# First projections in the setup, first expert weights ahead of the last scatters, last scatters one a unit

**Profile.** One profiled execution on the slowest core, in us unless ns is written; L12 is line 12 of the kernel. 1 busy time (PEld: TensorE's weight loads), 2 busy tenths in 40 slices (PEclk: granted clock), 3 DMA queues, 4 the chain that ended last, 5 costly groups with the idle time before them and its releaser, 6 DMA issues.

```text
span 1927.4 us, 29815 instructions
## 1 busy us (share of the span) xinstructions
PE 1846.1 (96%) x9758; PEld 1154.0 (60%) x9759; DVE 1092.0 (57%) x2232; ACT 859.7 (45%) x1576; POOL 815.1 (42%) x963
## 2 busy tenths in 40 slices
PE   5799999999999999999999879999999999999996
PEld 2344444444444444444444358888888888888885
DVE  4688888888988888988889612223111211111111
ACT  2466667666666666667666621111111111111110
POOL 2223323332254533256324635445675444545452
PEclk8999999999999999999999989999999999999998
DMA  3413222221322222132222156556886565656552
GB/s 90 77 55 97 87 78 89 94 89 62 100 81 82 80 93 88 65 98 88 76 77 82 24 180 164 144 132 135 138 152 168 134 152 136 150 144 144 151 139 25
DMA packets 197483, 204.27 MB, mean 106 GB/s; under 512 B 49960, under 2 KB 156448, under 8 KB 197344
## 3 DMA queue, kind: packets, MB, share of 16 engines
q1 hardware_dynamic: 165184, 164.74, 27.9%
q0 software_dynamic: 31360, 37.38, 12.7%
q10 hardware_dynamic: 800, 0.39, 0.1%
HBM read 115.37 MB, written 35.82 MB: 78 GB/s over the span
## 4 chain that ended last, share of the span: by engine, by line
PE 86%; DMA 3%; DVE 2%; ACT 2%; SPq 2%; issue 2%; POOL 2%; ACTq 0%; DVEq 0%; POOLq 0%
PE s L659 25%; PE s L499 21%; PE pv L672 13%; PE misc L499 12%; PE pv L499 11%; PE s L649 2%; SPq L1666 1%; DMA stacks<-parts 1%; PE misc L530 1%; DVE mx L1281 1%; POOL slots_scratch L1493 1%; PE misc L559 1%; PE misc L549 1%; ACT qk L822 1%; DMA out<-prob,meta 1%
## 5 line engine op out<-in xcount | busy, mean ns | idle before, releaser
L890 ACT ACTIVATE prob<-s 128x512 f32<-128x512 f32 x1024 | 598.4, 598 | 350.5 <-PE s L499 347.2
L1281 DVE TENSOR_REDUCE mx<-s 128x1 f32<-128x512 f32 x1024 | 673.8, 679 | 132.6 <-PE s L499 125.7
L499 PE MATMUL s<-stacks 101*128 101x512 bf16 (+1 forms) x2048 | 604.4, 384 | 38.0 <-DMA stacks<-parts 21.6
L659 PE MATMUL s<-xin,wup 128*128 128x256 f32 x2272 | 508.1, 381 | 5.7 <-DMA wup<-in_L_ffn_wp 5.7
L659 PEld LDWEIGHTS s<-xin,wup 128*128 128x128 f32 x2272 | 432.9, 191 | 67.0 <-issue 8.0
L499 PEld LDWEIGHTS s<-stacks 101*128 101x128 bf16 (+1 forms) x2048 | 172.8, 98 | 385.7 <-DVE mx L1281 196.1
L1531 POOL DMA_INDIRECT out<-prob,meta x142 | 225.9, 1591 | 344.7 <-DVE prob L1296 237.4
L922 ACT ACTIVATE xc<-s 128x512 f32<-128x512 f32 x142 | 84.8, 597 | 535.8 <-PE s L659 535.8
L1289 DVE TENSOR_TENSOR qk<-xc,s 128x512 f32<-128x512 f32 x142 | 97.5, 687 | 375.7 <-PE s L659 372.9
L499 PE MATMUL pv<-prob,vau 128*32 128x512 f32 x2048 | 274.1, 607 | 4.3 <-DVE o_turned L1255 2.2
L672 PE MATMUL pv<-wos,qk 128*128 x1136 | 258.4, 380 | 0.9 <-DVE qk L1289 0.9
(11 more groups left out here) (176 smaller groups left out, 1303.6 us busy)
## 6 DMA issues: line engine op xcount, KB each, us to landing
stacks<-parts SPq DMA_DIRECT2D x762, 64.0 KB
wup<-in_L_ffn_wg SPq DMA_DIRECT2D x71, 512.0 KB, 4.7
wup<-in_L_ffn_wp SPq DMA_DIRECT2D x71, 512.0 KB, 5.8
xin<-in_L_attn_x SPq DMA_DIRECT2D x16, 512.0 KB, 4.2
xres<-in_L_attn_x SPq DMA_DIRECT2D x16, 512.0 KB, 4.5
xn_scratch<-xn SPq DMA_DIRECT2D x16, 512.0 KB, 3.3
out<-xres SPq DMA_DIRECT2D x16, 512.0 KB, 4.2
wos<-in_L_ffn_wo SPq DMA_DIRECT2D x16, 256.0 KB, 2.8
```

Source lines behind the costliest of these rows:

```text
L499: return nc.tensor.matmul(o, l, r, start=start, stop=stop)
L659: last = nc.tensor.matmul(o[half][:, part * TILE:(part + 1) * TILE], wup[:, r % RING, which, k, (2 * half + part) * P:(2 * half + part + 1 ...
L890: nc.scalar.activation(prob[:, t % 2, u % GH, :], s2[:, u % 2, :], ACT.Exp).then_inc(exp_done, 1)
L1281: nc.vector.tensor_reduce(mx[:, g % 2, s % TT, s // TT:s // TT + 1], s1[:, s1_bank(g * STEP + s), :], AX_X, ALU.max)\
```

**Starting point.**

| what | value |
|---|---|
| profiled execution | 1929.13 us, span 1927.4 us |
| TensorE busy, granted clock | 1846.1 us (96%), 0.986 |
| VectorE, ScalarE, GpSimd busy | 1092.0, 859.7, 815.1 us |
| first scores of batch 0, of batch 1 in the chain of waits | 30.56 us, 93.08 us |
| last row maximum of the attention in that chain | 1090.48 us |
| scatters | 128, 1003 ns each |
| TensorE waits for the experts' first weights | 5.7 us |

**Task.**

```python
x = x + attention(layernorm(x))    # x: 16 x 512 x 256, 16 heads of 16, two score entries masked
x = x + ffn(layernorm(x))
# ffn: 8 experts, 256 -> 512 -> 256, relu(x wg) * (x wp) then wo;
# gates: 3 rounds of Sinkhorn over the 512 tokens of a batch and the 8 experts,
# the best 2 of 8 experts for each token, their gates normalized to one
```

**Patch.** The second half of the first batch's query and key projections and its value projections get negative places, so that they run in the setup, and are emptied there by ScalarE and VectorE. Two of the six DMAs that place the first keys move from ScalarE's queue to SyncE's. The clearing of rwT moves to the start of GpSimd's work. In SyncE's first_loads the weights of the first four tiles come before the wait for the scatters and before the slot lists. In the last two batches GpSimd may issue a scatter at every unit instead of every second one.

```diff
--- before.py
+++ after.py
@@ -90,6 +90,11 @@
 def placed(b, who, places):
+    if (b, who) == (0, "cur") and len(places) == 4:
+        return tuple(p - UNITS_A_BATCH for p in places)
     return tuple(p + LATE for p in places) if (b, who) == (BATCHES + 1, "routed") else places
@@ -122,7 +127,7 @@
         at = UNITS_A_BATCH * b
         for _, _, evac, who, places in MISC:
             if evac == "dve" and present(b, who):
-                work[at + placed(b, who, places)[-1] + 1] += 0.62
+                work[max(0, at + placed(b, who, places)[-1] + 1)] += 0.62
         if present(b, "cur"):
             for s in range(UNITS_A_BATCH):
                 work[at + s] += 0.62
@@ -189,7 +194,7 @@
             for b in range(BATCHES + 2) for name, arg, evac, who, places in MISC if present(b, who)]
     jobs += [(u, u, (name, it, n), ROUTE_EVACS[name])
              for u, steps in ROUTE_AT["pe"].items() for n, name, it in steps]
-    place, full, busy_to = {}, [0, 0], [-1, -1]
+    place, full, busy_to = {}, [0, 0], [-UNITS_A_BATCH - 1] * 2
     for first, last, key, evac in sorted(jobs, key=lambda j: j[:2]):
         bank = 0 if busy_to[0] <= busy_to[1] else 1
         assert first > busy_to[bank], (key, first, busy_to)
@@ -755,7 +760,17 @@
             for e in range(KT):
                 last = nc.tensor.transpose(s1[:, 0, e * NE:(e + 1) * NE], rw[:, e * P:(e + 1) * P], ident[0:NE, 0:NE])
             last.then_inc(w_turned, 1)
+            def first_projections(names):
+                for u in range(-UNITS, 0):
+                    for name, arg, _, who, places in MISC:
+                        places = placed(0, who, places)
+                        if name in names and u in places:
+                            job(0, name, arg, places.index(u), len(places))
+            pe.wait_ge(w_copied, 8)
+            first_projections(("q_proj", "k_proj"))
             pe.wait_ge(w_copied, 13)
+            first_projections(("v_proj",))
             pe.wait_ge(route_const, 3)
             for b in range(BODIES):
                 body(b)
@@ -833,7 +848,7 @@
             copy(rwT[:, :, 0:NE], s1[:, 0, 0:KT * NE].rearrange("p (k n) -> p k n", k=KT)).then_inc(w_copied, 1)
             act.wait_ge(q_split, 6)
-            for c in range(PAIRS):
+            for c in range(PAIRS - 2):
                 act.dma_start(kst[c * D:(c + 1) * D, 0:GH, :], parts[0:64, 0, 1, K_PART[c], :])\
                     .then_inc(stack_placed[0], 16)
@@ -955,6 +970,9 @@
                                 job(at, name, arg)
                         early(u)
+            for u in range(-UNITS, 0):
+                for name, arg, of in to_empty.get(u, ()):
+                    job(of, name, arg)
             for b in range(BODIES):
                 body(b)
@@ -1430,6 +1451,7 @@
             pool.wait_ge(ident_set, 2)
             nc.gpsimd.tensor_copy(identb[:, :], ident[:, :]).then_inc(ident_set, 1)
             nc.gpsimd.memset(edge[:, :, :], 0.0).then_inc(edge_set, 1)
+            nc.gpsimd.memset(rwT[:, :, :], 0.0).then_inc(rw_cleared, 1)
             pool.wait_ge(edge_set, 1)
             nc.gpsimd.memset(edge[:, K_LAST, N - 1:N], 1.0).then_inc(edge_set, 1)
             nc.gpsimd.memset(edge[:, K_FIRST, 0:1], 1.0).then_inc(edge_set, 1)
@@ -1580,11 +1602,10 @@
                         split_qk(b + 1, 0, qk)
                     for n, _, _ in ROUTE_AT["pool"].get(UNITS * b + at, ()):
                         begin_scatter(n)
-                    if at % (4 if b < ROUTED_EARLY else 2 if b < B else 1) == 0 and UNITS * b + at < MOE_UNIT:
+                    if at % (4 if b < ROUTED_EARLY else 1) == 0 and UNITS * b + at < MOE_UNIT:
                         scatter_some(1)
                     early(UNITS * b + at)
-            nc.gpsimd.memset(rwT[:, :, :], 0.0).then_inc(rw_cleared, 1)
             nc.gpsimd.memset(ones[:, :], 1.0).then_inc(route_const, 1)
             nc.gpsimd.memset(zrow[:, :], 0.0).then_inc(route_const, 1)
             pool.wait_ge(route_const, 2)
@@ -1702,11 +1723,11 @@
             def first_loads():
                 sp.wait_ge(table_set, 1)
+                for r in range(RING):
+                    load_up(r, r)
                 sp.wait_ge(entry_placed, 16 * slots_before(LAST_GROUP))
                 for r in range(METAS):
                     load_meta(r, r)
-                for r in range(RING):
-                    load_up(r, r)
             def pads():
@@ -1769,6 +1790,10 @@
             for c in range(PAIRS):
                 sp.dma_start(qst[c * D:(c + 1) * D, 0:GH, :], parts[0:64, 0, 0, Q_PART[c], :]).then_inc(stack_placed[0], 16)
+            sp.wait_ge(q_split, 6)
+            for c in range(PAIRS - 2, PAIRS):
+                sp.dma_start(kst[c * D:(c + 1) * D, 0:GH, :], parts[0:64, 0, 1, K_PART[c], :]).then_inc(stack_placed[0], 16)
             for b in range(B + 1):
                 body(b)
```

**Outcome.** The kernel needs nearly the same time, 0.24% less.

The changed kernel takes 1923.79 us (median; 1920.86 to 1925.32). The ratio to the kernel before, timed beside it at 1928.65 us, is 0.9976, with a 95% interval of 0.9966 to 0.9986. It is faster by 4.9 us where 11 us were forecast. The profiled execution took 1924.15 us (span 1922.4 us).

The account below looks back on a forecast made before the run. The kernel was taken to run batch by batch and tile by tile, so time won at two joints, fill (4 to 5 us) and handover (6 to 7 us), carries to the end: 1928.6 less about 11 gives 1918 us, range 1911 to 1924.

Parts of the forecast that it names:

- The fill: Stretch before and through the first batch's scores: projections and two evacuations leave its first 32 units; gain 4 to 5 us.
- The handover: Passage from attention to the experts: earlier weights and scatters start the experts near 1122 us, 6 to 7 us gained.
- the first 32 units would shrink to VectorE's pace: First batch: some 26 us falls to about 22 us, leaving 32 row maxima of 0.6 us and the next layer norm.
- a start of the scores at 29 to 30 us: First batch: scores, which waited until 30.3 us for their keys, were expected to start at 29 to 30 us.
- an earlier load of weights: Handover: 4 MB of expert weights load from about 1095 us; before, they landed at 1129.5 us.
- scatters that end near 1095 us: Handover: GpSimd's scatters, which ran to 1111.3 us before, were expected to end near 1095 us.
- slot lists queued behind 4 MB: Handover: slot lists wait behind the weights until some 1117 us, gathers behind them, so experts start near 1122 us.
- the late maxima: Last batch: GpSimd falls behind, third group's maxima come perhaps 3 us late; counted as inside the handover's estimate.
- The strongest way to end slower: Last batch stalled 8 us by GpSimd's lag, gathers held to about 1140 us: 1934 us; slower by over 0.2%: 0.05.

**Why the prediction was right in direction and wrong in size.**

**Main cause.** The kernel is faster because the first batch's remaining projections left the units of that batch. With the fill's parts alone (these projections in the setup, two key DMAs on SyncE's queue, the earlier clearing of rwT) it was by the medians 6.2 us faster in one session (ratio 0.9965, 0.9951 to 0.9978) and 5.4 us in another (0.9971, 0.9960 to 0.9982). That the projections carry this, and not the other two, is read from the traces; the three were not timed apart. The handover's two parts, weights ahead of the slot lists and one scatter a unit, win nothing: alone they gave a ratio of 1.0006 (0.9997 to 1.0015), and with them the kernel was 3.1 us slower than without them, side by side.

**The fill: 4 to 5 us forecast, about 6 us measured.** The forecast said that the first 32 units would shrink to VectorE's pace. They did: in the changed kernel VectorE is busy for 10.00 of the 10 us from 40 to 50 us, and its 0.60 us maxima are the chain. The forecast also gave a start of the scores at 29 to 30 us, and they started there in only three of the six traces with the changed fill: at 29.07, 29.28 and 29.30 us, and at 30.47, 30.58 and 30.75 us in the others, against 30.56 and 31.46 us in the two traces with the old fill. What decided was the value products ahead of them: they waited 2.2 to 2.7 us for ScalarE's evacuation and then took 3.69 us where the granted clock from 20 to 30 us was 1.00, and 5.38 us where it was 0.83. In the first pair of traces 2.4 us were won by the turn of the second batch's input, at unit 36 (56.8 us against 59.2 us), and 4.6 us by the second batch's start. The last step has a reason of its own: the wait for the second batch's keys, 8.2 us before, was 5.9 us after. But it was also 5.9 us with the handover alone changed, so it varies on its own; the two sessions' medians carry the 6 us, not one trace.

**The handover: 6 to 7 us forecast, none measured. This is the step that failed.** The forecast put it together from an earlier load of weights and scatters that end near 1095 us, held against slot lists queued behind 4 MB, and let the late maxima, "perhaps 3 us", vanish inside the estimate. (Its own times, 1129.7 us less 1122 us, make 7.7 us.) The scatters did end early, at 1088.6 us. Two things went otherwise.

First, TensorE's wait for the third group's maxima was 8.2 us, and it did not vanish. GpSimd takes 1.26 us a scatter; units of about 1.04 us hand it one each. With 26 scatters ahead of the third group's split (its rounding into three bf16 parts on GpSimd) instead of 13, the split came 11.6 us late: 13 more scatters are 16.4 us, and the 1.40 and 3.46 us for which GpSimd had stood idle ahead of its last two splits took up only 4.9 us of that. Behind the split the slack was 3.4 us, the lateness less the wait. The forecast's 3 us would be some 13 scatters at the 0.22 us by which a scatter is longer than a unit; it counted too few. TensorE then stood still inside the attention, and all that follows in its order moved along: SyncE reaches the first loads only behind the last group's maxima, so the weights were asked for at 1103.5 us, not at 1095 us. With a scatter at every second unit again, and nothing else put back, the wait was gone from the trace and the weights were asked for at 1090.4 us.

Second, the new order does not remove the wait at the experts' start; it changes what is waited for. The forecast had the lists landing near 1117 us, and the first landed at 1117.25 us; but the rows behind them took 4.72 us to land with the weights still coming in. They came at 1124.2 us and the products began at 1126.4 us, against 1122 us in a forecast that had not taken the fill's gain off. With a scatter at every second unit again and the weights still ahead of the lists, TensorE waited 8.1 us for the rows, about as long as it waits for rows and weights together with both parts put back (2.8 and 5.5 us), because the last scatter needed 8.18 us to land among the weights, and lists and rows come behind it.

The traces before and after add up by the time at which the second tile's input is turned, 1136.30 us before and 1131.26 us after. Behind it both run alike: 791.1 us to the end in each. TensorE reached the first transpose of the experts 2.3 us later (1120.7 us against 1118.4 us), that is 8.5 us lost in the last batch less 6.2 us of the fill; it then waited 3.7 us instead of 8.8 us; the last values took 0.5 us less and the first 16 products 1.7 us less. So 2.3 - 5.1 - 0.5 - 1.7 = -5.0 us. The last batch lost more (8.5 us) than the earlier loads brought (5.1, 0.5 and 1.7 us). The traces of the whole change and of the fill alone, taken side by side, show the same: the first products started 4.6 us later with the whole change, took 2.3 us less, and left the second tile 2.3 us late.

That 1923.79 us still lies inside the forecast's 1911 to 1924 us says nothing for the handover: the fill alone, forecast about 1 us too small, brought the gain.

**The strongest way to end slower** was a last batch stalled by 8 us, with the rows held to about 1140 us. The stall came at 8.2 us. The rows came at 1124.2 us, so the total did not follow.

**What the queue does.** With the weights' eight DMAs ahead of it in SyncE's queue, a list's DMA landed 6.84 us after its issue; with lists first, 1.8 us. The Trainium skill's page "DMA: Bandwidth & Descriptors", section "Queues, rings and completion order", says that each DMA engine takes the descriptors of one ring in order; this case's 6.84 us against 1.8 us agree. The last scatter, on GpSimd's own queue, took 8.18 us to land among the weights (scatters at every second unit, weights first) and 2.83 us without them (the fill alone). The same section says that an engine takes turns between queues, packet by packet; the 8.18 us agree in that another queue's traffic does slow a small transfer, and no run here shows the turns themselves.

**What stays open.** The size of the handover's loss, between no loss and some 3 us: 1.3 us by the handover alone, with an interval that holds zero, 3.1 us side by side with the fill. Whether the rate of the scatters or the order of the loads is worth something by itself was not separated: with the lists put back ahead of the weights the ratio was 0.9958, with a scatter at every second unit again 0.9957, and with both put back 0.9965, in one session and with intervals that overlap widely. By the medians each is harmless by itself and the two together cost; the runs do not prove it. Single traces point the same way: from the last turn of an attention input to the turn of the second tile's input they take 136.8 us with either part put back, 138.1 and 140.4 us with both put back, 142.3 and 141.6 us with the whole change, and 141.1 us before; but two traces of one kernel already differ by 2.3 us. Why the clock over the first value products was granted at 1.00 in some traces of one kernel and at 0.83 in others is open too.

**What to carry to other kernels.**

Before an in-order engine is given more work per unit, look at what stands next in its queue and who waits for it: the count of instructions ahead of that one, times the issue time from the trace, against the idle time that the engine shows ahead of it (here 13 more at 1.26 us against 1.40 and 3.46 us idle, so 11.5 us late). A load that is moved ahead of another on one queue, or into the time of another queue's small transfers, only pays if what is pushed back was not the next thing waited for. At a joint where three arrivals (rows, weights, the engine itself) come within a few microseconds, sum up all three before and after, and do not count the same gap twice.

**What the runs showed that was not expected.**

With the projections gone, TensorE had only scores at VectorE's pace from 40 to 50 us, and the granted clock there was 0.50, its lower level of 1.2 GHz; before, with projections between the scores, it was 0.83. It was still 0.65 from 50 to 60 us, against 1.00 before, and the ten scores that follow the maxima took 4.42 us, where at 1.00 two scores take 0.44 us, an estimated 2.2 us for ten. So part of the time freed in the fill was taken again by the clock.

A small scatter of 128 entries took 8.18 us to land beside 4 MB of weights, 5.4 us more than the 2.83 us without them.

The first 16 expert products took 6.63 us right behind a wait of 5.7 us before the change, 4.91 us with it, where a wait of 3.7 us came a little earlier, and 3.65 us with the lists put back ahead of the weights and no wait in front; the granted clock from 1120 to 1130 us was 0.60, 0.83 and 1.00. With a scatter at every second unit again they took 3.74 us although TensorE had waited 8.1 us: there the transposes and values between the wait and the products were slow, 1.09 and 1.87 us instead of 0.63 and 1.39 us. So these waits cost more than their own length, in whatever came next.
